# Set-up of a three-stage token tower: steps, phases and radii of all chunks on VectorE at 128 columns, orders of the four engines drawn anew

## The edit

The steps, phases and radii of both areas are now made together by VectorE, on 128 columns instead of 64; GpSimd keeps the fractions and drives of chunks 1 and 2. One exponential and one sine of ScalarE serve both areas, and one load brings rates, slopes and steps of both. The order lists of all four engines are new. VectorE's list now has the angles of chunk 1 ahead of the rows of chunk 0. The diff is cut: most of the order lists is left out.

```diff
 
         areas = [arena[:, 0:W0 + 848 + H], wdn_flat[:, SPARE:SPARE + W0 + 848 + H]]
         cc = [a[:, 0:W0].rearrange("p (k t) -> p k t", t=TC) for a in areas]
-        exps = [a[:, W0:W0 + 2 * TC + H] for a in areas]
+        setup = wdn_flat[:, SPARE + W0 + 848 + H:SPARE + W0 + 848 + 2 * H + 12 * TC]
+        rates2 = setup[:, 0:2 * TC]
+        slopes, log_dt, sine, cosine, turn = (setup[:, H + 2 * TC * n:H + 2 * TC * (n + 1)] for n in range(1, 6))
+        sine_cosine = setup[:, H + 6 * TC:H + 10 * TC]
         expw = [[a[:, W0 + 144 + k * TC:W0 + 144 + (k + 1) * TC] for k in range(3)] for a in areas]
         xri = [a[:, W0 + 336:W0 + 592].rearrange("p (r t b) -> p r t b", r=2, b=B) for a in areas]
         xt = [a[:, W0 + 592:W0 + 848].rearrange("p (r t b) -> p r t b", r=2, b=B) for a in areas]
...
         def dve_order(begins, steps, phases, radii, fractions, drives, inverse, angles, lead, params, coefs, level, rows_, unpack, scale, normalise, take_, gates, expand, relate, invert, factors, residual, fade, advance, output, attend, hidden, down):
             steps()
             phases()
-            angles(0)
             unpack(0)
             radii()
+            angles(0)
             scale(0, 0)
+            fractions()
+            drives()
             scale(0, 1)
-            fractions()
             lead(0)
-            drives()
             params(0)
             coefs(0)
+            unpack(1)
+            inverse()
             scale(0, 2)
             level(0, 0)
             level(0, 1)
...
             level(1, 0)
             level(1, 1)
             level(1, 2)
-            unpack(1)
-            inverse()
+            begins()
+            angles(1)
+            scale(1, 0)
             rows_(0)
-            scale(1, 0)
             normalise(0)
             scale(1, 1)
             scale(1, 2)
+            scale(1, 3)
+            params(1)
+            lead(1)
             unpack(2)
-            scale(1, 3)
-            begins()
-            angles(1)
+            coefs(1)
             gates(0, 0)
-            lead(1)
-            params(1)
-            coefs(1)
-            gates(0, 1)
             level(2, 0)
             level(2, 1)
             level(2, 2)
...
-        def pool_order(steps, phases, radii, fractions, drives, root, output, down):
-            steps()
-            phases()
-            radii()
+        def pool_order(fractions, drives, root, output, down):
             fractions()
+            drives()
             root(0, 0)
-            drives()
             root(1, 0)
             output(0)
             root(0, 1)
             root(2, 0)
             output(1)
+            root(1, 1)
             down(0)
-            root(1, 1)
             root(2, 1)
             down(1)
             down(2)
...
         def act_order(exps_, sines, copies, squares, trig, sides, negate, square, start, evac, diagonal, normalise, take_, taken, keys, values, opened, norms, gates, decays, expand, split, turned, recur, output, attend, hidden, down):
+            exps_()
+            sines()
             diagonal(0)
             diagonal(1)
             diagonal(2)
             diagonal(3)
+            squares(0)
             diagonal(4)
-            diagonal(5)
-            exps_(0)
-            diagonal(6)
-            diagonal(7)
-            sines(0)
-            exps_(1)
+            negate(0)
             trig(0)
-            squares(0)
-            negate(0)
             square(0)
-            sines(1)
             sides(0)
             start(0)
             start(1)
+            copies(1)
+            copies(2)
+            diagonal(5)
+            squares(1)
+            sides(1)
+            negate(1)
             evac(0)
             evac(1)
+            trig(1)
+            diagonal(6)
             normalise(0, 0)
+            diagonal(7)
             normalise(0, 1)
-            copies(1)
-            squares(1)
-            trig(1)
-            negate(1)
+            squares(2)
+            start(2)
+            square(1)
             take_(0, 0)
-            sides(1)
-            square(1)
             gates(0, 0)
-            start(2)
-            copies(2)
+            start(3)
+            take_(0, 1)
...
 
         @block.sync
         def _(sp):
...
 
             def second_range():
-                sp.dma_start(exps[1][:, 0:2 * TC], ins["exps1"]).then_inc(set_in[1], 16)
                 sp.dma_start(cc[1][:, 0:3, :], ins["coef1"]).then_inc(set_in[1], 16)
                 sp.dma_start(xri[1], ins["x1"]).then_inc(x_in[1], 16)
 
...
                 elif last and last[0] == "invert" and last[2] == 2:
                     dve.wait_ge(k_inv, last[1] + 1)
 
-            def named():
-                return [cc[0][:, i, :] for i in range(14)]
-
             def steps():
 
                 dve.wait_ge(set_in[0], 16 * N_SET)
-                k, f, bits = expw[0][0], expw[0][1], expw[0][2].bitcast(I32)
-                log_dt = exps[0][:, 0:TC]
+                k, f, bits = sine, cosine, turn.bitcast(I32)
                 step(dve.tensor_scalar(k, log_dt, 1.0 / math.log(2.0), 126.0, ALU.mult, ALU.min))
                 step(dve.tensor_scalar(k, k, -126.0, ROUND, ALU.max, ALU.add))
                 step(dve.tensor_scalar(k, k, -ROUND, None, ALU.add))
...
 
             def phases():
 
-                ai, br, bi, ar, t1, t2, s_, c_, em, er, ei_, t3, fr, fi = named()
-                dt, theta, u = exps[0][:, 0:TC], em, u1[:, 0:TC]
-                step(dve.tensor_tensor(theta, ai, dt, ALU.mult))
+                theta, t1, t2 = sine, cosine, turn
+                step(dve.tensor_tensor(theta, slopes, log_dt, ALU.mult))
                 step(dve.tensor_scalar(t1, theta, TWO_PI_INV, None, ALU.mult))
                 step(dve.tensor_scalar(t1, t1, ROUND, -ROUND, ALU.add, ALU.add))
                 step(dve.scalar_tensor_tensor(t2, t1, -C1, theta, ALU.mult, ALU.add))
                 step(dve.scalar_tensor_tensor(t2, t1, -C2, t2, ALU.mult, ALU.add))
-                go(dve.tensor_scalar(s_, t2, 0.5, None, ALU.mult))
-                step(dve.tensor_scalar(c_, t2, 0.5, math.pi / 2, ALU.mult, ALU.add))
-                dve.tensor_scalar(c_, c_, PI_SAFE, None, ALU.min).then_inc(sin_in, 1)
-                dve.tensor_scalar(u, t2, TWO_PI_INV, None, ALU.mult).then_inc(a_u, 1)
+                go(dve.tensor_scalar(sine, t2, 0.5, None, ALU.mult))
+                step(dve.tensor_scalar(cosine, t2, 0.5, math.pi / 2, ALU.mult, ALU.add))
+                dve.tensor_scalar(cosine, cosine, PI_SAFE, None, ALU.min).then_inc(sin_in, 1)
+                dve.tensor_scalar(expw[1][1], t2[:, TC:], TWO_PI_INV, None, ALU.mult)
+                dve.tensor_scalar(u1[:, 0:TC], t2[:, 0:TC], TWO_PI_INV, None, ALU.mult).then_inc(a_u, 1)
 
             def radii():
 
-                ai, br, bi, ar, t1, t2, s_, c_, em, er, ei_, t3, fr, fi = named()
-                dt, rho, one = exps[0][:, 0:TC], expw[0][0], power[:, 0, 0:TC]
+                t1, em = turn, log_dt
                 dve.wait_ge(exp_out, 1)
                 dve.wait_ge(a_u, 1)
-                go(dve.scalar_tensor_tensor(rho, exps[0][:, TC:2 * TC], -1.0, dt, ALU.mult, ALU.mult))
-                go(dve.tensor_scalar(ar, exps[0][:, TC:2 * TC], -1.0, None, ALU.mult))
-                go(dve.tensor_scalar(decay_rate[:], exps[0][:, 2 * TC:2 * TC + H], -1.0, None, ALU.mult))
-                settle()
-                step(dve.tensor_scalar(t1, rho, -18.0, 1.0 / 32, ALU.max, ALU.mult))
+                go(dve.tensor_scalar(decay_rate[:], setup[:, 2 * TC:2 * TC + H], -1.0, None, ALU.mult))
+                step(dve.tensor_scalar(rates2, rates2, -1.0, None, ALU.mult))
+                step(dve.tensor_tensor(t1, rates2, log_dt, ALU.mult))
+                step(dve.tensor_scalar(t1, t1, -18.0, 1.0 / 32, ALU.max, ALU.mult))
                 step(dve.tensor_scalar(em, t1, 1.0 / math.factorial(9), None, ALU.mult))
                 for q in range(8, 0, -1):
                     step(dve.scalar_tensor_tensor(em, em, 1.0 / math.factorial(q), t1, ALU.add, ALU.mult))
                 for _ in range(5):
                     step(dve.scalar_tensor_tensor(em, em, 2.0, em, ALU.add, ALU.mult))
-                dve.tensor_scalar(one, em, 1.0, None, ALU.add).then_inc(a_one, 1)
+                dve.tensor_scalar(expw[1][2], em[:, TC:], 1.0, None, ALU.add)
+                dve.tensor_scalar(power[:, 0, 0:TC], em[:, 0:TC], 1.0, None, ALU.add).then_inc(a_one, 1)
 
             def fractions():
 
-                ai, br, bi, ar, t1, t2, s_, c_, em, er, ei_, t3, fr, fi = named()
+                ai, br, bi, _, t1, t2, _, _, _, er, ei_, t3, fr, fi = (cc[0][:, i, :] for i in range(14))
+                ar, s_, c_, em = (a[:, 0:TC] for a in (rates2, sine, cosine, log_dt))
                 dve.wait_ge(sin_out, 1)
                 dve.wait_ge(a_one, 1)
                 go(dve.tensor_scalar(t1, em, 1.0, 2.0, ALU.add, ALU.mult))
...
             def moved(out_, a, by):
```

(138 more changed lines are left out.)

336 lines of the change are left out of this document (138 added, 198 removed).

## What the kernel has to compute

```python
# token stage (x is C_ri; H = 192 steps, N = 64 modes, L = 512 columns)
dt = jnp.exp(log_dt)
A = -jnp.exp(inv_A_real) + 1j * A_imag
dtA = A * dt[:, None]
C = (B * C) * (jnp.exp(dtA) - 1.0) / A
V = jnp.exp(dtA[:, :, None] * jnp.arange(512))
h = 2.0 * jnp.einsum('chn,hnl->chl', C, V).real
# attention: projections, causal convolution of 4 taps, silu, l2norm, gated delta rule with 16 heads, norm, gate, output
h = h + attn(layernorm(h))
# feed-forward: weights decoded from 4-bit codes and scales, I = 1408
y = (silu(gate) * up) @ w_down.T
h = h + y / sqrt(mean(y * y) + 1e-6)
```

## Where the time went without the edit

| | |
|---|---|
| median of 3 runs | 308.12 us |
| the profiled execution: its own time, span of its slowest core | 307.15 us, 305.4 us |
| VectorE busy | 209.4 us, 69% |
| TensorE matmuls busy | 205.6 us, 67% |
| ScalarE busy, GpSimd busy | 127.5 us, 68.0 us |
| 30 to 45 us: VectorE, GpSimd busy | 14.50 us, 13.21 us |
| 105 to 120 us: VectorE, TensorE busy, granted clock | 14.29 us, 12.69 us, 0.69 |
| the angles of one chunk on VectorE | 0.89 + 0.98 + 0.89 us |

### Profiler output for the unedited kernel

One profiled execution on the slowest core, in us unless ns is written; L12 is line 12 of the kernel. 1 busy time (PEld: TensorE's weight loads), 2 busy tenths in 40 slices (PEclk: granted clock), 3 DMA queues, 4 the chain that ended last, 5 costly groups with the idle time before them and its releaser, 6 DMA issues.

```text
span 305.4 us, 9093 instructions; the slowest of 8 cores (303.3 to 305.4 us)
## 1 busy us (share of the span) xinstructions
PE 205.6 (67%) x3760; PEld 169.1 (55%) x3760; DVE 209.4 (69%) x517; ACT 127.5 (42%) x295; POOL 68.0 (22%) x123
## 2 busy tenths in 40 slices
PE   0000011029967389779366999999999989999990
PEld 0000011019956279658136997676899777499840
DVE  4999997846799999998989885648599223311100
ACT  2995111026997826365413500247962215221100
POOL 0888889980000100004012000032100000100000
PEclk9999999999999859769786999999999999999997
DMA  6897011010000000100002005200100000010001
GB/s 134 174 294 202 26 39 41 0 45 8 2 2 0 3 2 3 52 6 4 2 3 52 2 2 101 61 7 0 37 2 0 4 5 4 0 28 9 2 0 34
DMA packets 7401, 10.63 MB, mean 35 GB/s; under 512 B 2240, under 2 KB 4160, under 8 KB 7360
## 3 DMA queue, kind: packets, MB, share of 16 engines
q1 hardware_dynamic: 7360, 10.05, 13.4%
HBM read 9.26 MB, written 0.79 MB: 33 GB/s over the span
## 4 chain that ended last, share of the span: by engine, by line
PE 53%; DVE 5%; ACT 3%; issue 2%; POOL 1%; POOLq 0%; DVEq 0%; ACTq 0%
PE ps L1887 29%; PE ps L2074 10%; PE ps L2040 4%; PE ps L2014 2%; PE ps L2030 1%; PE ps L1996 1%; PE ps L2005 1%; DVE cv L1201 1%; PE ps L1957 1%; PE ps L1882 1%; PE ps L2031 1%; ACT xm L1823 0%; ACT arena L1802 0%; PE ps L1987 0%; DVE tab L1134 0%
## 5 line engine op out<-in xcount | busy, mean ns | idle before, releaser
L1887 PEld LDWEIGHTS ps<-x2T_sg,wgu 128*128 128x128 f32 x528 | 64.3, 199 | 6.7 <-issue 4.5
L1887 PE MATMUL ps<-x2T_sg,wgu 128*128 128x128 f32 x528 | 66.9, 284 | 0.8 <-ACT x2T_sg L1829 0.7
L1902 PE MATMUL ps<-tab 128*32 128x32 f32 x384 | 5.4, 214 | 49.0 <-DVE tab L1134 49.0
L2074 PE MATMUL ps<-wdn,hid 128*128 128x512 f32 x66 | 32.3, 605 | 0.0
L1902 PEld LDWEIGHTS ps<-tab 128*32 128x32 f32 x384 | 4.6, 125 | 49.7 <-DVE tab L1134 49.3
L1557 ACT ACT_TABLE_LOAD x22 | 28.2, 1283 | 1.1 <-PEq L2086 0.7
L1887 PE MATMUL ps<-xT,wqkv 128*128 128x128 f32 x192 | 27.9, 308 | 0.9 <-ACT xT L1670 0.9
L1887 PEld LDWEIGHTS ps<-xT,wqkv 128*128 128x128 f32 x192 | 26.7, 222 | 2.8 <-issue 1.4
L1526 POOL TENSOR_TENSOR stat<-stat,consts 128x1 f32<-128x1 f32 x6 | 3.8, 637 | 106.5 <-DVE stat L1190 106.4
L1838 ACT ACTIVATE x2T_sg<-ps 128x256 f32<-128x256 f32 (+1 forms) x18 | 6.6, 366 | 43.9 <-PE ps L1887 43.9
L1392 DVE TENSOR_TENSOR hid<-x2T_sg,ps 128x256 f32<-128x256 f32 (+1 forms) x18 | 7.1, 396 | 24.2 <-ACT x2T_sg L1838 24.0
(11 more groups left out here) (269 smaller groups left out, 469.5 us busy)
## 6 DMA issues: line engine op xcount, KB each, us to landing
wqkv<-in_wqkv SPq DMA_DIRECT2D x1, 2048.0 KB, 10.6
code<-in_dnp SPq DMA_DIRECT2D x5, 256.0 KB, 3.2
code<-in_gup SPq DMA_DIRECT2D x6, 192.0 KB, 3.6
wg<-in_wg SPq DMA_DIRECT2D x1, 1024.0 KB, 16.8
wo<-in_wo SPq DMA_DIRECT2D x1, 1024.0 KB, 6.9
out<-htok SPq DMA_DIRECT2D x24, 32.0 KB, 1.7
x2T_sg<-in_gus SPq DMA_DIRECT2D x24, 24.0 KB, 3.1
drdi<-in_dns SPq DMA_DIRECT2D x3, 128.0 KB, 4.0
```

What stands on the lines that cost most here:

```text
L1887: i = pe.matmul(dst, left(k), right(k), start=(k == 0), stop=(k == n - 1))
L1902: i = pe.matmul(out_[:, col:col + NB], left, right, start=True, stop=True)
L2074: i = pe.matmul(ps[:, 0, :], hid[:, k, :], wdn[:, k, :], start=(k == 0), stop=(k == KF - 1))
```

## On the chip

The kernel now needs 0.96% more time.

The change makes the kernel slower: the ratio to the kernel before is 1.0096, 95% interval 1.0074 to 1.0118. On 307.8 us that is 310.8 us, 2.9 us more (its comparable executions took 310.5 to 311.5 us).

What follows compares the result with a forecast made beforehand. VectorE was taken to bound the set-up: 8.3 us of waits removed, 2.9 us of work added, net 5.4 us, of which 4.3 us kept: 308.1 - 4.3 = 303.8 us, range 299.0 to 308.3.

Steps and rivals of the forecast that it cites:

- GpSimd's chain leaves VectorE's path, 8.3 us of waits: Set-up: VectorE's waits for GpSimd, 5.4 us before chunk 1's angles and 2.9 us before the reciprocal, should vanish.
- 2.9 us more work on VectorE: Set-up: about 41 VectorE operations grow from 64 to 128 columns, 2.5 us, plus two new copies of some 0.2 us.
- The first normalised tile at about the old time, 64 to 66 us: Set-up end: chunk 1's angles (some 2.8 us) and one scaling precede chunk 0's rows, so its first tile comes no earlier.
- 5.4 us less ahead of the middle part, 4.3 us of it kept: VectorE has net 5.4 us less before the heavy middle part; an estimated 4.3 us reaches the end.
- TensorE keeps what was gained in its busy part, and the reordering shifts small pieces either way: Feed-forward part, TensorE busy 57 of 60 us: keeps the gain, adds nothing; middle-part reordering counted only in the range.
- The strongest way to a slower kernel: Set-up: first projection some 2 us later, chunk 0's chain sets the pace, about 310 us; slower by over 0.5%: 0.13.

## Review

### Why the prediction was wrong

It said 303.8 us and faster; measured was a ratio of 1.0096, 2.9 us slower, outside its range of 299.0 to 308.3 us. The main cause is the new order of the pieces behind chunk 0's attention. With the changed set-up and early orders kept and only the late orders put back, the kernel took 305.07 us, ratio 0.9913, against 1.0096 with them: 5.6 us.

- **GpSimd's chain leaves VectorE's path, 8.3 us of waits.** Right in kind, too large in size. Both waits, 5.4 and 2.9 us, are gone from the profile after. But they were read on one core: the first was 5.4 to 5.7 us on all eight, the second 2.9 us on two, 1.2 us on five and 0.6 us on one. VectorE's idle time up to 110 us fell by 6.7 us on the median core (18.8 to 12.1 us). And the shorter chain alone does not end the first wait: with the old orders 3.6 to 4.4 us of it stay, as the drives still stand behind the root of chunk 0.
- **2.9 us more work on VectorE.** Near: its busy total on core 1 went from 209.40 to 211.67 us, 2.3 us more.
- **The first normalised tile at about the old time, 64 to 66 us.** Right: 65.3 us, against 64.5.
- **5.4 us less ahead of the middle part, 4.3 us of it kept.** Too large. The second normalisation of chunk 0 starts 5.6 us earlier, which looks like it, but TensorE has then started 32 products fewer; where both kernels have done the same products, the changed kernel is 4.8 us ahead. With the old orders throughout, the new set-up took 304.74 us, ratio 0.9896 (0.9866 to 0.9926): a gain of 3.2 us and not 4.3.
- **TensorE keeps what was gained in its busy part, and the reordering shifts small pieces either way.** This step failed. The prediction put the new late orders at nothing in its sum, and gave no reason. A stretch with 57 of 60 us busy has almost no slack, so an order that puts in pauses loses their whole length, and often more behind them. From the second normalisation of chunk 0 to that of chunk 2 the cores took 110.4 us in place of 103.6.
- **The strongest way to a slower kernel was a late first projection.** It was not that way: chunk 0 started on time and ran ahead. That the time came out near the 310 us named for this way is chance.

How the late orders lose it: in the changed kernel TensorE pauses 1.8 to 2.3 us in the middle of the 64 products of 32x32 of one recurrence piece of chunk 2, which stands directly behind 32 other small ones, and 0.7 to 2.2 us in a like place of chunk 1. No engine releases these pauses. With each of them the granted clock is 0.5, 1.2 GHz, for 3.4 or 6.8 us, and eight feed-forward products take 2.08 us in place of 1.16. Before the change the clock stays at 1.00 for 133 us there, even on the one core that paused once, for 1.7 us in chunk 1; a pause alone does not always bring the clock down. In the Trainium skill, TensorE: Matmul & The Clock Gate, section "What's actually happening", the throttled clock is the default and activity releases it; the traces agree, as the clock fell on 18 of the 20 cores that paused at this place of chunk 2, in the changed kernel and in two others measured here.

The test was the reverse: in the kernel with the changed set-up and the old orders (304.74 us) one such piece was moved behind other small products, and the pause (1.6 to 2.5 us on every core), the half clock (3.4 or 6.8 us) and 4.9 us came with it. On one of the eight cores the clock fell 0.6 us ahead of the pause, in the run of small products itself, which has short waits of its own. That a packed run of small products brings pause, half clock and loss at this place is shown; how the loss divides between pause and clock is not.

Spreading the pieces in both chunks of the changed kernel removed every half-clock stretch in that part and brought the ratio from 1.0096 to 0.9998, 3.0 us. It hardly shortened the pauses, 4.9 us in sum against 5.6. The other 2.6 us of the 5.6 go with waits of 0.4 to 0.9 us each for VectorE and ScalarE and with pauses of up to 1.5 us that stayed; they were not told apart.

A part of the loss is the spread of the cores. A half-clock stretch lasts 3.4 us on one core and 6.8 us on another, and the time is that of the slowest of eight. In comparable executions the slowest core is 1.8 us above the median core before (36 executions) and 3.7 us in the changed kernel (4). The median core lost only 1.0 us (304.35 to 305.3 us), the slowest 2.8 us (306.15 to 308.9). With the small products spread in both chunks and no half clock there, the slowest core came back to 306.1 us, and the median one to 304.5.

What stays an inference is why TensorE pauses. It does so at the same place of its list, product 3351, on all cores of ordinary clock in the three kernels with small products packed there (the changed one, the kernel before with the new late orders alone, and the one with the single moved piece; 20 cores), and in none of the others. The page of the profile shows 30 packets of 0.49 MB in all on the instruction queue, 16 KB each, and in those three kernels one of them starts within 0.8 us of the beginning of the pause on each such core (on core 1 of the changed kernel at 246.43 us, the pause at 246.53). The places say more. TensorE's own sequence, loads, products and waits together, is 7680 instructions in each kernel, 30 times 256. From the recurrence of chunk 0 on (product 768), the traces of the eight kernels measured here have 160 pauses of 0.6 us or more that no engine releases, and 159 of them stand 187 or 188 instructions behind a multiple of 256, whatever the order. In the Trainium skill, Runtime: NRT & Kernel Launch, section "Instruction fetch mechanics", instructions are refilled in 16 KiB blocks of 256, and the cost of crossing a block is "mostly hidden". The packet size and the spacing of the pauses agree with it; the traces show places where up to 2.6 us are not hidden, if this is the cause. Which places pause depends on the order: product 1091 with the new early orders, 3351 with the packed answer. No run changed the loading by itself.

### What to carry to other kernels

When a change moves work and redraws the orders as well, measure the two apart: here the moved work gained 3.2 us and the late orders lost 5.6 us. Compare two kernels at a point where both have done the same work: the second normalisation of chunk 0 showed a lead of 5.6 us, the same count of products 4.8 us. In a part where TensorE is nearly always busy, look for what an order does to it there: keep runs of very small products short, with large ones between them, for one such run with its pause cost 4.9 us here. When pauses have no releaser, count at which instruction they stand. On eight cores a loss whose length varies from core to core counts with its longest case.

### What the runs showed of the hardware

- TensorE can stop with no engine to wait for: 1.6 to 2.5 us at product 3351, in the three kernels that had small products packed there, and not at all in the kernel that differs from one of them by a single moved piece.
- Such pauses keep to fixed places of TensorE's instruction sequence: 159 of 160, in eight kernels with different orders, stand 187 or 188 instructions behind a multiple of 256.
- With the pause at product 3351 the granted clock was 0.5 for 3.4 or 6.8 us on 18 of 20 cores, differently on different cores of the same run (in the changed kernel 0.5 near 250 us for 6.8 us on core 1 and 3.4 us on the other five). On 17 it fell during the pause or up to 1.8 us behind it, on one 0.6 us ahead of it; on two cores, with pauses of 2.1 and 1.8 us, it stayed at 1.00.
- GpSimd's small operations were slower beside a busy VectorE, a difference seen and not tested: the second step of the root, on a 128x1 tile, took 0.27 us before, with VectorE idle, and 1.26 us after, beside VectorE's weight decoding. The root's two steps took 2.5 us in place of 0.97 (64.42 to 65.39 us), which took back part of the wait that was gone.
